# Attention output kept transposed up to the output projection: softmax sums moved by small DMAs, divided on GpSimd, loaded as weights

## The chip, the cores and the metric

One Trainium2 chip, one core of it. The metric is the device time of one execution in microseconds (us). TensorE is called PE here, its weight loads PEld, VectorE DVE, ScalarE ACT, GpSimd POOL, SyncE SP.

## The reference

One transformer layer in fp32 on an input of 4 x 2048 tokens of 256 numbers:

```python
q, k, v = (split_heads(x @ W + b) for W, b in ((Wq, bq), (Wk, bk), (Wv, bv)))   # 16 heads of 16
scores = einsum("bhqd,bhkd->bhqk", q, k) / 4 + slope[h] * (key - query)          # ALiBi
ctx = softmax(scores) @ v                       # back to (B, S, 256)
x = layernorm(x + ctx @ Wo + bo)
# fp4(a): blocks of 16 along the last axis, scale = max|a| / 6, rounded to the FP4 grid
h = silu(fp4(x) @ fp4(w_gate).T) * (fp4(x) @ fp4(w_up).T)      # 704 wide
x = layernorm(x + fp4(h) @ fp4(w_down).T)
```

## The kernel before, in words

Three blocks run one after another, and no engine enters a block before all have left the one ahead. `project_block` makes q, k and v. `attend_block` takes 64 steps: 16 units (a batch and four heads) of 4 steps, each with 512 queries against all 2048 keys. `ffn_block` takes 64 tiles of 128 tokens through the output projection, both layer norms and the FP4 feed-forward part.

**Attention step.** A step has 16 groups of four "ticks" (t = 0 to 63), one tick a head and 128 keys. For each tick PE writes the scores, keys by queries, into one of three PSUM banks called `ring` (L630), and ACT writes their exponential to `probs` (L704). After the four ticks of a group PE runs the four products of the group before, V's 32 columns as weights and probs as the moving side (L561), into `pv_bank`: row 32h + e of it is column e of head h, for 512 queries. Columns 0 to 15 are the values, column 16 is 1.0, so row 32h + 16 is the softmax sum. Between them PE computes the row maxima of the next step (L545), reduced by DVE (L715); four small transposes put the maxima back as rows (`maxt`, L554). POOL copies V for the step after next (L526, L529).

The order is a list written in code (`ring_order`): each entry takes the next of the three banks, and `ring_free` makes PE wait until the entry three places back has been read. One entry a step, `("ctx", 0)` ahead of tick 10, is for the result of the step before: ACT has copied pv_bank to `ctxT` (L684), PE turns it by four 128x128 transposes (L624), DVE takes the reciprocal of the sums and multiplies (L735, L737), and SP stores it to DRAM as tokens by 256 (L483). In step 0 there is no step before: the transposes are skipped, and the entry still takes its place.

All DMAs go out on SP's queue, in order: at the start of a unit ten loads of the next unit's q and k, some 3 MB, and in each step one store of the result and one small move of the maxima (L476).

**Feed-forward tile.** The tiles are pipelined: in round n PE works on tiles n+2 (transposes of the attention output `ctx_in`, L960, copied to `cT` by ACT, L1033), n+1 (output projection, L970), n-1 (transposes of the quantised x, L950, copied by ACT, L1028; gate and up, L936) and n-3 (transposes of h, L986 and L994; down, L1009). ACT's order in a round is: xqT copy, cT copy, first hqT copy (L1038), |x| (L1021), two hqT copies, |h|, silu, and the output of tile n-4 (`out_tile`, L1059).

Of the kernel before, what the change touches and what calls it, by code (L numbers as in the profile page):

```python
# [18 lines left out]
B, S, E = 4, 2048, 256  # L19
# [27 lines left out]
CTX_TICK = HG * 2 + 2  # L47
# [322 lines left out]
def attend_block(nc, io, keep, scratch):  # L370
# [3 lines left out]
    with ExitStack() as ctx:  # L374
# [8 lines left out]
        ctxn = sb("ctxn", [P, QT, HG * D])  # L383
        rden = sb("rden", [P, QT, HG])
# [11 lines left out]
        pv, v_ready, ones_ready = sem("pv_done"), sem("v_ready"), sem("ones_ready")  # L396
        ctx_copied, ctx_tr, ctx_rden = sem("ctx_copied"), sem("ctx_transposed"), sem("ctx_rden")
# [4 lines left out]
        ones = sb("ones", [P, KT, HG, 1])  # L402
# [40 lines left out]
        with nc.Block() as block:  # L443
            @block.sync
            def _(sp):
# [32 lines left out]
                cdst = scratch["ctx"].rearrange("(b c t p) (g e) -> b c g p t e", b=B, c=S // QC, p=P, g=NG)  # L478
# [17 lines left out]
                def four_steps(u, first, last):  # L496

                    if not last:
                        if not first:

                            sp.wait_ge(score, 4 * TICKS * u)
                        load(u + 1, (u + 1) % 2)
                    for i in range(4):
                        it, j = 2 * u + i // 2, i % 2
                        if not (first and i == 0):
                            store_ctx(*((it, 0) if j else (it - 1, 1)))
                        if not (last and i == 3):
                            store_max(*after(it, j))
# [4 lines left out]
                four_steps(UNITS - 1, False, True)  # L513
                store_ctx(LAST, 1)
                sp.wait_ge(ctx_stored, 16 * STEPS)

            @block.gpsimd
            def _(pool):
                for j in range(2):
                    nc.gpsimd.memset(vb[j][:], 0.0).then_inc(v_set, 1)  # L520
                nc.gpsimd.memset(ones[:], 1.0).then_inc(v_set, 1)
                pool.wait_ge(v_set, 3)

                def copy(it, j):

                    nc.gpsimd.tensor_tensor(vb[j][:, :, :, D:D + 1], ones[:], ones[:], ALU.mult).then_inc(ones_ready, 1)  # L526
# [6 lines left out]
                with pool.Fori(1, LAST + 1) as it:  # L533
                    for j in range(2):
                        pool.wait_ge(pv, KT * (2 * it + j - 1))
                        copy(it, j)

            @block.tensor
            def _(pe):
# [25 lines left out]
                def ring_free(n, step, exps, first):  # L565
# [6 lines left out]
                    if what == "score":  # L572
                        pe.wait_ge(exped, exps + (t + 1))
                    elif what == "ctx":
                        if not first:
                            pe.wait_ge(ctx_norm, step)
                    else:
                        pe.wait_ge(m_evac, step + 2)
# [15 lines left out]
                def step_body(it, j, first, last):  # L594
# [15 lines left out]
                    for g in range(KT):  # L610
                        if g == MAX_GROUPS and not no_second and not (isinstance(it, int) and unit(it + 1) == 0):
                            pe.wait_ge(loaded, loads)
                        for h in range(HG):
# [5 lines left out]
                            if t == CTX_TICK and not first:  # L619
                                n = RING_AT["ctx", 0]  # L620
                                ring_free(n, step, exps, first)
                                pe.wait_ge(ctx_copied, step)
                                for i in range(QT):
                                    mm = nc.tensor.transpose(ring[n % 3][:, i * P:(i + 1) * P],  # L624
                                                             ctxT[:, i * P:(i + 1) * P], keep["ident"][:])
                                mm.then_inc(ctx_tr, 1)
# [13 lines left out]
                            elif t == 1:  # L640
                                pe.wait_ge(ones_ready, step + 1)
# [27 lines left out]
                n = RING_AT["ctx", 0]  # L669
                pe.wait_ge(exped, TICKS * STEPS)  # L670
                pe.wait_ge(ctx_copied, STEPS)
                for t in range(QT):
                    mm = nc.tensor.transpose(ring[n % 3][:, t * P:(t + 1) * P], ctxT[:, t * P:(t + 1) * P], keep["ident"][:])
                mm.then_inc(ctx_tr, 1)

            @block.scalar
            def _(act):
# [34 lines left out]
            def _(dve):  # L712
# [16 lines left out]
                def norm_ctx(step, first_store):  # L729

                    a = ring[RING_AT["ctx", 0] % 3][:].rearrange("p (t h e) -> p t h e", t=QT, h=HG)
                    dve.wait_ge(ctx_tr, step + 1)
                    if not first_store:
                        dve.wait_ge(ctx_stored, 16 * step)
                    nc.vector.reciprocal(rden[:], a[:, :, :, D]).then_inc(ctx_rden, 1)  # L735
                    dve.wait_ge(ctx_rden, step + 1)
                    nc.vector.tensor_tensor(ctxn[:].rearrange("p t (h d) -> p t h d", h=HG), a[:, :, :, 0:D],  # L737
                                            rden[:].unsqueeze(3).to_broadcast([P, QT, HG, D]), ALU.mult).then_inc(ctx_norm, 1)

# [5 lines left out]
                at = EARLY + (CTX_TICK + 1) // 2  # L745
# [3 lines left out]
                def step_body(it, j, first, last):  # L749
                    step = held(dve, regs[0], 2 * it + j, STEPS)  # L750
                    slots = held(dve, regs[1], SLOTS * (2 * it + j + 1), SLOTS * STEPS)
                    if last:
                        norm_ctx(step - 1, False)
                        return
                    dve.get_value_cache().nocache = True
                    for n in range(EARLY, SLOTS):
                        if n == at and not first:
                            norm_ctx(step - 1, isinstance(it, int) and step == 1)
# [8 lines left out]
                norm_ctx(STEPS - 1, False)  # L767


def ffn_block(nc, io, keep, scratch):  # L770
# [4 lines left out]
    with ExitStack() as ctx:  # L775
# [7 lines left out]
        cx = sb("ctx_in", [P, 4, E])  # L783
        xn = sb("x_in", [P, 4, E])
        cT, xqT, hqT = sb("cT", [P, 2 * P]), sb("xqT", [P, 2 * P]), sb("hqT", [P, HT * P])
# [19 lines left out]
        names = """c_tr x_tr gate up wo_mm rs2_tie nmean2 nbias2 ha_tr hb_tr down  # L805
                   cT_done xqT_done silu ha_done hb_done
# [33 lines left out]
        with nc.Block() as block:  # L840
            @block.sync
            def _(sp):
                def load(t):
# [10 lines left out]
                def body(v, j):  # L854
                    here, ahead, done = tile(v, j, 0), tile(v, j, 4), tile(v, j, -4)
                    if here and ahead:
                        sp.wait_ge(s["c_tr"], here[0] + 1)
# [72 lines left out]
            def _(pe):  # L930
# [10 lines left out]
                def body(v, j):  # L941
# [10 lines left out]
                    if t := tile(v, j, 2):  # L952
                        n, v2, j2 = t
                        pe.wait_ge(in_loaded[j2], 32 * (v2 + 1))
                        if positive(n - 5):
                            pe.wait_ge(s["ha_done"], n - 5)
                        if positive(n):
                            pe.wait_ge(s["cT_done"], n)
# [3 lines left out]
                    if t := tile(v, j, 1):  # L962
                        n = t[0]
                        pe.wait_ge(s["cT_done"], n + 1)
# [4 lines left out]
                        for k in range(2):  # L969
                            mm = nc.tensor.matmul(OB[:, 0:E], cT[:, k * P:(k + 1) * P], wo[:, k, :], start=k == 0, stop=k == 1)  # L970
# [7 lines left out]
                    if t := tile(v, j, -3):  # L978
                        n = t[0]
                        pe.wait_ge(s["hq_done"], n + 1)  # L980
                        if ahead := tile(v, j, 2):
                            pe.wait_ge(s["cT_done"], ahead[0] + 1)
# [33 lines left out]
            def _(act):  # L1016
# [6 lines left out]
                def body(v, j):  # L1023
# [5 lines left out]
                    if t := tile(v, j, 2):  # L1029
                        act.wait_ge(s["c_tr"], t[0] + 1)  # L1030
                        if positive(t[0]):
                            act.wait_ge(s["wo_mm"], t[0])
                        nc.scalar.copy(cT[:], HB[:, 0:2 * P]).then_inc(s["cT_done"], 1)  # L1033
# [111 lines left out]
def build(nc, io):  # L1145
# [4 lines left out]
        "ctx": nc.dram_tensor("context", (TOK, E), f32, kind="Internal").ap(),  # L1150
# [60 lines left out]
```

## Time and profile before

| | |
|---|---|
| median of 3 runs | 3869.35 us (3868.48 to 3870.16) |
| the profiled execution, its own time | 3868.8 us |
| its span, first to last instruction | 3867.0 us |
| PE, DVE, ACT, POOL busy | 98%, 82%, 69%, 15% of the span |
| projection; attention; feed-forward | to about 185; 186 to 3212; 3212 to 3867 us |

Times in rows are us from the span's start. A matmul or a weight load in fp32 shows as two instructions, and since matmuls overlap, the distance between starts says more than a duration.

### The profile page before, as it was taken

What the parts mean: (1) busy time and instruction counts of PE and PEld (TensorE: products, weight loads), DVE (VectorE), ACT (ScalarE), POOL (GpSimd) and SP (SyncE); (2) the same over time, 40 slices, a digit from 0 to 9 for tenths busy, and PEclk for the clock granted to TensorE, in tenths of its full rate; (3) what the DMA queues carried; (4) which work ended last, traced back from release to release, by engine and by line L of the source; (5) the groups of instructions that cost most, each with busy time, mean ns of one, the idle gap of its engine ahead of it and who ended that gap; (6) DMA issues with size and microseconds to landing.
All of it is one profiled execution on the core that took longest, in us unless ns stands there. A gap on an engine that the chain in (4) does not pass through costs nothing. (4 is left out here: it accounts for less than half of the span.)

```text
span 3867.0 us, 77222 instructions
## 1 busy us (share of the span) xinstructions
PE 3795.1 (98%) x20140; PEld 1462.0 (38%) x20140; DVE 3167.7 (82%) x3808; ACT 2653.3 (69%) x4945; POOL 577.0 (15%) x843
## 2 busy tenths in 40 slices
PE   9889999999999999999999999999999998999998
PEld 5513333333333333333333333333333324777776
DVE  7778888888888888888888888888888855888887
ACT  5537777777777777777777777777777773443333
POOL 0000000000000000000000000000000004777776
PEclk9969999999999999999999999999999999999999
DMA  8730202020202020201102020202020001111110
GB/s 208 185 57 4 37 3 36 4 36 3 36 3 36 3 36 3 36 18 23 27 12 36 3 36 3 36 3 36 3 38 3 3 3 42 39 40 40 41 41 25
DMA packets 103373, 123.90 MB, mean 32 GB/s; under 512 B 42604, under 2 KB 95492, under 8 KB 100252
## 3 DMA queue, kind: packets, MB, share of 16 engines
q1 hardware_dynamic: 103334, 123.41, 16.1%
q8 instruction: 21, 0.34, 0.0%
q14 instruction: 18, 0.15, 0.0%
HBM read 80.91 MB, written 41.94 MB: 32 GB/s over the span
## 5 line engine op out<-in xcount | busy, mean ns | idle before, releaser
L715 DVE TENSOR_REDUCE slot_max<-max_bank 128x1 f32<-128x1024 f32 x2048 | 2416.7, 1219 | 488.9 <-PE max_bank L545 488.8
L704 ACT ACTIVATE probs<-ring 128x512 f32<-128x512 f32 x4096 | 2235.3, 598 | 645.6 <-PE ring L630 590.1
L630 PE MATMUL ring<-q_stack,k_stack 104*128 (+1 forms) x4096 | 1407.8, 382 | 6.4 <-ACT probs L704 6.1
L545 PE MATMUL max_bank<-k_stack,q_stack 102*128 (+1 forms) x4096 | 1238.3, 383 | 27.0 <-DMA k_stack<-k_parts 21.6
L561 PE MATMUL pv_bank<-probs,v_step 128*32 128x512 f32 x8192 | 1091.0, 605 | 0.1
L630 PEld LDWEIGHTS ring<-q_stack,k_stack 104*128 (+1 forms) x4096 | 392.7, 96 | 1247.9 <-issue 843.1
L545 PEld LDWEIGHTS max_bank<-k_stack,q_stack 102*128 (+1 forms) x4096 | 398.0, 98 | 416.6 <-DVE slot_max L715 37.4
L526 POOL TENSOR_TENSOR v_step<-ones 128x64 f32<-128x64 f32 x64 | 19.4, 303 | 2854.6 <-PE pv_bank L561 2854.6
L936 PE MATMUL gu_bank<-gate_up_T,xqT 128*128 128x352 f32 x1024 | 329.1, 465 | 1.6 <-ACT xqT L1028 1.5
L561 PEld LDWEIGHTS pv_bank<-probs,v_step 128*32 128x32 f32 x8192 | 161.1, 108 | 401.5 <-ACT probs L704 365.7
L936 PEld LDWEIGHTS gu_bank<-gate_up_T,xqT 128*128 128x128 f32 x1024 | 185.7, 191 | 98.1 <-ACT xqT L1028 13.5
L1009 PE MATMUL d_bank<-down_T,hqT 128*128 128x256 f32 (+1 forms) x768 | 191.5, 391 | 1.5 <-ACT hqT L1038 1.5
L1059 ACT ACTIVATE out_tile<-z,nbias,rstd 128x256 f32<-128x256 f32 x64 | 38.4, 601 | 185.8 <-POOL nbias L920 185.8
L1009 PEld LDWEIGHTS d_bank<-down_T,hqT 128*128 128x128 f32 (+1 forms) x768 | 141.9, 191 | 50.4 <-issue 21.5
L1038 ACT COPY hqT<-h_bank 128x384 f32<-128x384 f32 x64 | 30.7, 479 | 157.1 <-PE h_bank L986 157.1
L886 POOL TENSOR_TENSOR h_small<-h,rs_tie 128x704 f32<-128x704 f32 x64 | 99.8, 1560 | 6.1 <-POOL rs_tie L896 2.1
L886 POOL TENSOR_TENSOR hq<-h_small,h_scale 128x704 f32<-128x704 f32 x64 | 88.9, 1388 | 5.0 <-DVE h_small L133 5.0
L886 POOL TENSOR_TENSOR xq<-x_small,x_scale 128x256 f32<-128x256 f32 x64 | 79.9, 1248 | 28.9 <-DVE x_small L133 28.9
L680 ACT COPY max_rows<-ring 8x512 bf16<-8x512 bf16 x64 | 36.4, 569 | 61.4 <-PE ring L554 61.4
L883 POOL TENSOR_TENSOR rstd<-var_eps,minus_half 128x1 f32<-128x1 f32 x128 | 70.4, 550 | 10.0
L128 DVE SCALAR_TENSOR_TENSOR x_big<-x_c,x_small 128x256 f32<-128x256 f32 x64 | 50.8, 794 | 25.4 <-ACT x_c L1021 25.4
L970 PE MATMUL o_bank<-wo,cT 128*128 128x256 f32 x256 | 68.1, 390 | 0.0
(100 smaller groups left out, 2013.5 us busy)
## 6 DMA issues: line engine op xcount, KB each, us to landing
k_stack<-k_parts SPq DMA_DIRECT2D x96, 256.0 KB
q_parts<-parts_q SPq DMA_DIRECT2D x64, 192.0 KB, 2.9
k_parts<-parts_k SPq DMA_DIRECT2D x64, 192.0 KB, 3.1
q_stack<-q_parts SPq DMA_DIRECT2D x15, 768.0 KB
xT<-in_xT SPq DMA_DIRECT2D x16, 512.0 KB, 3.7
context<-ctxn SPq DMA_DIRECT2D x64, 128.0 KB, 2.0
ctx_in<-context SPq DMA_DIRECT2D x64, 128.0 KB, 2.1
x_in<-in_x SPq DMA_DIRECT2D x64, 128.0 KB, 2.1
```

The source lines that it names most:

```text
L128: self.nc.vector.scalar_tensor_tensor(self.big, self.c, 1.5, self.small, mybir.AluOpType.max, mybir.AluOpType.add).then_inc(self.done[5], 1)
L545: mm = nc.tensor.matmul(mbank[n % 2][:, i * 512:(i + 1) * 512], qst[0:K_MAX, bass.ds(b + (h * S + qt * P), P)], kst[0:K_MAX, bass.ds(kb + ...
L561: mm = nc.tensor.matmul(pvbank[32 * h:32 * h + 32, :], vb[j][:, g, h, :], probs[:, (HG * g + h) % (2 * HG), :], start=g == 0, stop=g == KT ...
L630: nc.tensor.matmul(ring[n % 3][:], kst[0:K_ALL, bass.ds(keys + (h * S + g * P), P)], qst[0:K_ALL, bass.ds(queries + h * S, QC)], start=Tru ...
L704: nc.scalar.activation(probs[:, t % (2 * HG), :], ring[RING_AT["score", t] % 3][:], ACT.Exp).then_inc(exped, 1)
L715: nc.vector.tensor_reduce(smax[:, n:n + 1], mbank[n % 2][:], axis=AX.X, op=ALU.max).then_inc(mslot, 1)
L883: nc.gpsimd.tensor_tensor(rstd[i][:], ve[i][:], mhalf[:], ALU.pow).then_inc(s[f"rstd{i + 1}"], 1)
L886: return nc.gpsimd.tensor_tensor(out[:].rearrange("p (b w) -> p b w", w=16), q[:].rearrange("p (b w) -> p b w", w=16), sc[:].unsqueeze(2). ...
L936: mm = nc.tensor.matmul(G[:, 2 * which + half, 0:F // 2], xqT[:, k * P:(k + 1) * P], keep["gu"][:, k, which, half * 352:half * 352 + 352], ...
L970: mm = nc.tensor.matmul(OB[:, 0:E], cT[:, k * P:(k + 1) * P], wo[:, k, :], start=k == 0, stop=k == 1)
L1009: mm = nc.tensor.matmul(DB[:, 0:E], hqT[0:w, k * P:(k + 1) * P], keep["down"][0:w, k, :], start=k == 0, stop=k == HT - 1)
L1059: nc.scalar.activation(ot[:, j2 % 2, :], z[:, j2 % 2, :], ACT.Identity, bias=nbias[:], scale=rstd[1][:]).then_inc(s["out_done"], 1)
```

## The change

The result is no longer turned to tokens by columns. V's columns 16 to 31 are all 1.0, so that rows 16 to 31 of each head's 32 hold the sum 16 times. ACT still copies pv_bank to `ctxT`. SP then moves these 16 rows of each head beside the value rows, to `den`, by four DMAs; POOL raises `den` to the power -1 (128x512) and multiplies; SP stores the 16 value rows of each head by four DMAs to a DRAM tensor of 256 rows by 8192 tokens. The feed-forward block loads that as [128 rows, 2, 128 tokens] and uses it as the weights of the output projection; its transposes and ACT's cT copy are gone. The ring keeps its entry, now `("free", 0)`, with nothing in it.

```diff
-            if HG * g + h == CTX_TICK:
-                order.append(("ctx", 0))
+            if HG * g + h == FREE_TICK:
+                order.append(("free", 0))
...
+                def spread_den(it, j):
+                    sp.wait_ge(ctx_copied, 2 * it + j + 1)
+                    for h in range(HG):
+                        sp.dma_start(den[32 * h:32 * h + D, :], ctxT[32 * h + D:32 * h + 2 * D, :]).then_inc(den_loaded, 16)
+
                 def store_ctx(it, j):
                     sp.wait_ge(ctx_norm, 2 * it + j + 1)
...
-                    sp.dma_start(d.rearrange("b c g p t e -> p (b c g t) e"), ctxn[:]).then_inc(ctx_stored, 16)
+                    for h in range(HG):
+                        sp.dma_start(d[:, :, :, h * D:(h + 1) * D, :].rearrange("b c g e t -> (b c g e) t"),
+                                     ctxn[32 * h:32 * h + D, :]).then_inc(ctx_stored, 16)
...
+                def normalise(step, first):
+                    pool.wait_ge(den_loaded, HEAD_DMAS * step + HEAD_DMAS)
+                    if not first:
+                        pool.wait_ge(ctx_stored, HEAD_DMAS * step)
+                    nc.gpsimd.tensor_tensor(rden[:], den[:], mone[:].to_broadcast([P, QC]), ALU.pow).then_inc(inverted, 1)
+                    pool.wait_ge(inverted, step + 1)
+                    nc.gpsimd.tensor_tensor(ctxn[:], ctxT[:], rden[:], ALU.mult).then_inc(ctx_norm, 1)
...
+                with pool.Fori(2, LAST + 1) as it:
                     for j in range(2):
                         pool.wait_ge(pv, KT * (2 * it + j - 1))
+                        normalise(2 * it + j - 2, False)
                         copy(it, j)
+                for j in range(2):
+                    normalise(2 * LAST + j, False)
...
-                            if t == CTX_TICK and not first:
-                                n = RING_AT["ctx", 0]
-                                ring_free(n, step, exps, first)
-                                pe.wait_ge(ctx_copied, step)
-                                for i in range(QT):
-                                    mm = nc.tensor.transpose(ring[n % 3][:, i * P:(i + 1) * P],
-                                                             ctxT[:, i * P:(i + 1) * P], keep["ident"][:])
-                                mm.then_inc(ctx_tr, 1)
...
                 def copy_ctx(step):
                     act.wait_ge(pv, KT * (step + 1))
+                    if not (isinstance(step, int) and step == 0):
+                        act.wait_ge(ctx_norm, step)
                     nc.scalar.copy(ctxT[:], pvbank[:]).then_inc(ctx_copied, 1)
...
-                def norm_ctx(step, first_store):
...
-                    nc.vector.reciprocal(rden[:], a[:, :, :, D]).then_inc(ctx_rden, 1)
...
-                    for dst, src in ((cx, scratch["ctx"]), (xn, io["x"])):
-                        sp.dma_start(dst[:, j2, :], src[bass.ds(n * P, P), :]).then_inc(in_loaded[j2], 16)
+                    sp.dma_start(cx[:, j2], cv[:, :, bass.ds(n * P, P)]).then_inc(in_loaded[j2], 16)
+                    sp.dma_start(xn[:, j2, :], io["x"][bass.ds(n * P, P), :]).then_inc(in_loaded[j2], 16)
...
-                        for k in range(2):
-                            mm = nc.tensor.transpose(HB[:, k * P:(k + 1) * P], cx[:, j2, k * P:(k + 1) * P], ident[:])
-                        mm.then_inc(s["c_tr"], 1)
...
-                            mm = nc.tensor.matmul(OB[:, 0:E], cT[:, k * P:(k + 1) * P], wo[:, k, :], start=k == 0, stop=k == 1)
+                            mm = nc.tensor.matmul(OB[:, 0:E], cx[:, j2, k, :], wo[:, k, :], start=k == 0, stop=k == 1)
...
-                        nc.scalar.copy(cT[:], HB[:, 0:2 * P]).then_inc(s["cT_done"], 1)
```

What stands on PE around tick 10 of a step, before the change; `ring` on the left of an arrow is a score or, with `ctxT`, the transposes:

```order
L561 MATMUL pv_bank<-probs,v_step 32x512 [waits exp_done,ctx_copied]
L561 MATMUL pv_bank<-probs,v_step 32x512 x3
L630 MATMUL ring<-q_stack,k_stack 128x512 [waits exp_done]
L545 MATMUL max_bank<-k_stack,q_stack 128x512 [waits slot_max_done]
L545 MATMUL max_bank<-k_stack,q_stack 128x512
L630 MATMUL ring<-q_stack,k_stack 128x512 [waits exp_done]
L624 MATMUL ring<-ident,ctxT 128x128 [waits ctx_copied,exp_done]
L624 MATMUL ring<-ident,ctxT 128x128 x3
L630 MATMUL ring<-q_stack,k_stack 128x512 [waits exp_done]
```

And after it:

```order
L590 MATMUL pv_bank<-probs,v_step 32x512 [waits exp_done,ctx_copied]
L590 MATMUL pv_bank<-probs,v_step 32x512 x3
L648 MATMUL ring<-q_stack,k_stack 128x512 [waits exp_done]
L574 MATMUL max_bank<-k_stack,q_stack 128x512 [waits slot_max_done]
L574 MATMUL max_bank<-k_stack,q_stack 128x512
L648 MATMUL ring<-q_stack,k_stack 128x512 [waits exp_done] x2
```

The two scores of ticks 9 and 10 now follow each other, and the second of them waits, as before, for the exponential of tick 8, the entry three places back.

POOL in one step of the attention loop, after the change, up to the wait that opens the next step (before it there were only L526, a 128x64 product, and the V copy, L529, in each step):

```order
L549 TENSOR_TENSOR softmax_inverse<-softmax_den,minus_ones 128x512 [waits ctx_stored,den_loaded]
L551 TENSOR_TENSOR ctxn<-ctxT,softmax_inverse 128x512 [waits den_inverted]
L542 ISA x2
L542 COPY v_step<-v_all 128x64x16
L561 REGISTER_ALU
L546 ISA [waits pv_done]
```

The power and the product of the step before stand ahead of the V copy of the step to come.

PE in the feed-forward block, from the transposes of xq to those of hq, before:

```order
L950 MATMUL t_bank<-ident,xq 128x128 [waits f_xqT_done]
L950 MATMUL t_bank<-ident,xq 128x128
...
L960 MATMUL h_bank<-ident,ctx_in 128x128 [waits f_cT_done]
L960 MATMUL h_bank<-ident,ctx_in 128x128
L966 REGISTER_ALU [waits f_cT_done]
L970 MATMUL o_bank<-wo,cT 128x256 [waits f_y1]
L970 MATMUL o_bank<-wo,cT 128x256
L936 MATMUL gu_bank<-gate_up_T,xqT 128x352 [waits f_silu,f_xqT_done]
L936 MATMUL gu_bank<-gate_up_T,xqT 128x352 x3
```

After:

```order
L948 MATMUL t_bank<-ident,xq 128x128 [waits f_xqT_done,f_hb_done,f_xq_done]
L948 MATMUL t_bank<-ident,xq 128x128
L958 MATMUL o_bank<-wo,ctx_in 128x256 [waits f_y1,f_in0]
L958 MATMUL o_bank<-wo,ctx_in 128x256
L934 MATMUL gu_bank<-gate_up_T,xqT 128x352 [waits f_silu,f_xqT_done]
L934 MATMUL gu_bank<-gate_up_T,xqT 128x352 x3
```

Between the xq transposes and gate there is only the output projection now; gate's wait for ACT's copy of xqT stays.

## Rows read from the trace of the kernel before

**Rows 1.** Windows of the trace, attention and feed-forward: us, then each engine's busy time.
```profile
1000.00:3100.00 2100.00, 2100.00 (x11981) 650.82 (x11984) 1757.20 (x1679) 1624.51 (x2995) 58.55 (x90) 1.00 0.12 19
3240.00:3850.00 610.00, 605.92 (x2613) 425.22 (x2612) 523.45 (x1181) 241.23 (x559) 479.02 (x681) 1.00 0.12 38
```

**Rows 2.** Timeline of PE, ticks 8 to 16 of one step.
```profile
2016.11 0.39 PE L630 MATMUL ring<-q_stack,k_stack 104*128 x1
...
2016.99 0.60 PE L624 MATMUL ring<-ident,ctxT 128*128 128x128 f32 x4
2017.43 0.38 PE L630 MATMUL ring<-q_stack,k_stack 104*128 x1
...
2019.39 0.39 PE L630 MATMUL ring<-q_stack,k_stack 104*128 x1
...
2022.22 0.39 PE L630 MATMUL ring<-q_stack,k_stack 104*128 x1
```

**Rows 3.** Timeline of weight loads, ticks 8 to 12 of step 0, without transposes.
```profile
257.48 0.10 PEld L630 LDWEIGHTS ring<-q_stack,k_stack 104*128 104x128 bf16 x1 [0.84 <-ACT probs L704]
...
258.62 0.10 PEld L630 LDWEIGHTS ring<-q_stack,k_stack 104*128 104x128 bf16 x1 [0.59 <-ACT probs L704]
...
260.59 0.10 PEld L630 LDWEIGHTS ring<-q_stack,k_stack 104*128 104x128 bf16 x1 [0.84 <-issue]
```

**Rows 4.** The transposes' line: count, duration in ns min/median/max, first and last start.
```profile
L624 PEld LDWEIGHTS ring<-ident,ctxT x252: 139/141/144, 304.2 to 3172.1; 128*128 128x128 f32 x126
```

**Rows 5.** GpSimd by line: the power, an addition, a product, the V copy.
```profile
L883 POOL TENSOR_TENSOR rstd<-var_eps,minus_half x128: 548/550/554, 3223.2 to 3863.2; 128x1 f32<-128x1 f32 x128
...
L881 POOL TENSOR_TENSOR var_eps<-mean_var,eps x128: 187/194/837, 3222.9 to 3862.9; 128x1 f32<-128x1 f32 x128
...
L906 POOL TENSOR_TENSOR xb<-x_in,bo_all x64: 722/907/912, 3217.5 to 3823.9; 128x256 f32<-128x256 f32 x64
...
L529 POOL COPY v_step<-v_all x64: 1037/1038/1039, 187.9 to 3124.4; 128x1024 f32 x62, 128x1024 f32<-128x1024 f32 x2
```

**Rows 6.** SP's timeline at a unit's start, and landing times of the store.
```profile
1917.18 1.48 SPq L452 DMA_DIRECT2D q_stack<-q_parts  x3
...
1926.62 0.41 SPq L483 DMA_DIRECT2D context<-ctxn  x1
...
DMA to landing us min/median/max: 2.0/2.0/17.4
```

**Rows 7.** Timeline of all engines, end of attention, start of feed-forward.
```profile
3208.06 0.59 ACT L684 COPY ctxT<-pv_bank 128x512 f32<-128x512 f32 x1 [1.19 <-PE pv_bank L561]
...
3209.75 0.42 DVE L737 TENSOR_TENSOR ctxn<-ring,rden 128x256 f32<-128x256 f32 x1
3210.20 0.37 SPq L483 DMA_DIRECT2D context<-ctxn  x1
3212.58 0.10 POOL L871 MEMSET minus_half<- 128x1 f32 x1 [87.14 <-POOLq L443]
```

**Rows 8.** Timeline of one round of feed-forward, all engines.
```profile
3517.37 0.60 ACT L1059 ACTIVATE out_tile<-z,nbias,rstd 128x256 f32<-128x256 f32 x1 [2.99 <-POOL nbias L920]
...
3517.88 0.35 ACT L1028 COPY xqT<-t_bank 128x256 f32<-128x256 f32 x1
...
3518.28 2.07 PEld L936 LDWEIGHTS gu_bank<-gate_up_T,xqT 128*128 128x128 f32 x8 [0.30 <-ACT xqT L1028]
...
3520.75 0.49 PE L986 MATMUL h_bank<-ident,hq 128*128 128x128 f32 x3
...
3521.71 0.42 ACT L1021 ACTIVATE x_c<-x_small 128x256 f32<-128x256 f32 x1
...
3527.01 0.60 ACT L1059 ACTIVATE out_tile<-z,nbias,rstd 128x256 f32<-128x256 f32 x1 [2.92 <-POOL nbias L920]
```

**Rows 9.** Waits in 500 us of feed-forward: total us, times, longest.
```profile
PEld gu_bank L936 <- ACT xqT L1028: 10.1, 40, 0.3
```

**Rows 10.** The chain that ended last, in order of time, one piece.
```profile
3517.30 0.22 PE h_bank L960 x2
```

More of the change, by code:

```diff
@@ L46 @@
 PER_GROUP = SLOTS // KT
-CTX_TICK = HG * 2 + 2
+FREE_TICK = HG * 2 + 2
 MAXT_TICK = HG * 13 + 3
@@ L382, in attend_block @@
         ctxT = sb("ctxT", [P, QC])
-        ctxn = sb("ctxn", [P, QT, HG * D])
-        rden = sb("rden", [P, QT, HG])
+        ctxn = sb("ctxn", [P, QC])
+        den = sb("softmax_den", [P, QC])
+        rden = sb("softmax_inverse", [P, QC])
+        mone = sb("minus_ones", [P, 1])
         smax = sb("slot_max", [P, SLOTS])
@@ L513, in _ @@
                 four_steps(UNITS - 1, False, True)
+                spread_den(LAST, 1)
                 store_ctx(LAST, 1)
-                sp.wait_ge(ctx_stored, 16 * STEPS)
+                sp.wait_ge(ctx_stored, HEAD_DMAS * STEPS)
             @block.gpsimd
@@ L529, in copy @@
                     nc.gpsimd.tensor_copy(vb[j][:, :, :, 0:D], src.rearrange("p t (h d) -> p t h d", h=HG)).then_inc(v_ready, 1)
+                def normalise(step, first):
[5 more added lines that the diff above has]
+                    nc.gpsimd.tensor_tensor(ctxn[:], ctxT[:], rden[:], ALU.mult).then_inc(ctx_norm, 1)
                 for j in range(2):
                     copy(0, j)
-                with pool.Fori(1, LAST + 1) as it:
+                for j in range(2):
+                    pool.wait_ge(pv, KT * (1 + j))
+                    normalise(j, j == 0)
+                    copy(1, j)
+                with pool.Fori(2, LAST + 1) as it:
                     for j in range(2):
                         pool.wait_ge(pv, KT * (2 * it + j - 1))
+                        normalise(2 * it + j - 2, False)
                         copy(it, j)
+                for j in range(2):
+                    normalise(2 * LAST + j, False)
             @block.tensor
@@ L573, in ring_free @@
                         pe.wait_ge(exped, exps + (t + 1))
[L574 to L577, printed above, removed]
+                    elif what == "maxt":
                         pe.wait_ge(m_evac, step + 2)
@@ L668, in _ @@
                 pv_group(TICKS * (STEPS - 1), STEPS - 1, 1, KT - 1)
[L669 to L674, printed above, removed]
             @block.scalar
@@ L727, in finish_max @@
                     nc.vector.tensor_tensor(mparts[:, :, 1, :], negm[:], mparts[:, :, 0, :], ALU.subtract).then_inc(m_lo, 1)
-                def norm_ctx(step, first_store):
[L731 to L734, printed above, removed]
-                    nc.vector.reciprocal(rden[:], a[:, :, :, D]).then_inc(ctx_rden, 1)
-                    dve.wait_ge(ctx_rden, step + 1)
-                    nc.vector.tensor_tensor(ctxn[:].rearrange("p t (h d) -> p t h d", h=HG), a[:, :, :, 0:D],
-                                            rden[:].unsqueeze(3).to_broadcast([P, QT, HG, D]), ALU.mult).then_inc(ctx_norm, 1)
                 for n in range(SLOTS):
@@ L752, in step_body @@
                     if last:
-                        norm_ctx(step - 1, False)
                         return
@@ L756, in step_body @@
                     for n in range(EARLY, SLOTS):
-                        if n == at and not first:
-                            norm_ctx(step - 1, isinstance(it, int) and step == 1)
                         reduce_slot(slots, n)
@@ L782, in ffn_block @@
         eps = sb("eps", [P, 1])
-        cx = sb("ctx_in", [P, 4, E])
+        cx = sb("ctx_in", [P, 4, 2, P])
         xn = sb("x_in", [P, 4, E])
-        cT, xqT, hqT = sb("cT", [P, 2 * P]), sb("xqT", [P, 2 * P]), sb("hqT", [P, HT * P])
+        xqT, hqT = sb("xqT", [P, 2 * P]), sb("hqT", [P, HT * P])
         xb, y, z = sb("xb", [P, E]), sb("y", [P, E]), sb("z", [P, 2, E])
@@ L803, in ffn_block @@
         HB, TB, OB, DB = ps("h_bank", [P, 512]), ps("t_bank", [P, 512]), ps("o_bank", [P, 512]), ps("d_bank", [P, 512])
-        names = """c_tr x_tr gate up wo_mm rs2_tie nmean2 nbias2 ha_tr hb_tr down
-                   cT_done xqT_done silu ha_done hb_done
+        names = """x_tr gate up wo_mm rs2_tie nmean2 nbias2 ha_tr hb_tr down
+                   xqT_done silu ha_done hb_done
                    xb_done ve1 ve2 rstd1 rstd2 xq_done hq_done
@@ L856, in body @@
                     if here and ahead:
-                        sp.wait_ge(s["c_tr"], here[0] + 1)
+                        sp.wait_ge(s["wo_mm"], here[0] + 1)
                         sp.wait_ge(s["xb_done"], here[0] + 1)
@@ L951, in body @@
                         mm.then_inc(s["x_tr"], 1)
-                    if t := tile(v, j, 2):
+                    if t := tile(v, j, 1):
                         n, v2, j2 = t
                         pe.wait_ge(in_loaded[j2], 32 * (v2 + 1))
[L955 to L958, printed above, removed]
-                        for k in range(2):
-                            mm = nc.tensor.transpose(HB[:, k * P:(k + 1) * P], cx[:, j2, k * P:(k + 1) * P], ident[:])
-                        mm.then_inc(s["c_tr"], 1)
-                    if t := tile(v, j, 1):
-                        n = t[0]
-                        pe.wait_ge(s["cT_done"], n + 1)
                         if positive(n):
@@ L980, in body @@
                         pe.wait_ge(s["hq_done"], n + 1)
-                        if ahead := tile(v, j, 2):
-                            pe.wait_ge(s["cT_done"], ahead[0] + 1)
                         if positive(n):
```

28 lines of the change are left out of this document (11 added, 17 removed).

## The prediction, made before the changed kernel ran

> **What bounds the kernel now.** I read the windows first, then the timeline inside one attention step and one feed-forward round, and last the waits.
>
> In attention PE is busy the whole time and DVE 84% and ACT 77% of it [rows 1]. Busy PE alone proves little, so I looked at distances. A plain group of four ticks (4 scores, 4 maxima products, 4 value products) takes 22.22 - 19.39 = 2.83 us, and the group with the transposes 19.39 - 16.11 = 3.28 [rows 2]. So the transposes cost 0.45 us a step and nothing hides them: from the start of the four (16.99) to the next score (17.43) lie 0.44 us. The reader should see that PE sets the pace here and that DVE, ACT and POOL wait for it. The steps are (3172.1 - 304.2) / 62 = 46.26 us apart [rows 4].
>
> In feed-forward PE is busy too (606 of 610 us), but POOL works 479 and DVE 523 [rows 1], and here a loop over several engines closes. I followed one round from ACT's output of one tile to the next: out_tile starts at 3517.37, right behind it ACT copies xqT (3517.88 to 3518.23), PE loads gate's weights at 3518.28, reaches the transposes of hq at 3520.75, ACT has copied these and starts |x| at 3521.71, and over DVE and POOL (xq, the second norm's power, nbias) out_tile starts again at 3527.01, released by POOL [rows 8]. Each link starts within about 0.1 us of the end of the one before. That is 9.64 us a round, and neither the transposes of ctx_in nor the cT copy is a link of it. PE's own work is just as long: in 40 of some 52 rounds (500 / 9.64) gate's weights wait for xqT, 10.1 us in all [rows 9], and in the other 12 PE comes last. Both limits lie on each other.
>
> **The change, part by part.** The sum is made against the profiled execution's own 3868.8 us (span 3867.0); the median of 3869.35 is 0.55 us above it, which is nothing here.
>
> *Transposes in attention (63 in the loop's path, 252 records / 4 [rows 4]).* Taking them out doesn't give 0.45 us. The ring entry stays and stays empty, so tick 10 still needs the bank order, that is the exponential of tick 8. Before, the transposes filled that wait. Step 0 shows what is left, since its entry is empty already: tick 8 at 257.48, tick 10's weights held until 258.62, released by ACT, next group at 260.59: 3.11 us [rows 3]. So 3.28 - 3.11 = 0.17 us a step, 63 x 0.17 = **-10.7 us**. Bounds: -10 to, if nothing waited, 63 x 0.45 = -28. I take the step-0 value, since it is the same order with the same durations.
>
> *DVE's reciprocal and product, POOL's 128x64 product, ACT's extra wait for ctx_norm.* DVE has 16% free, POOL over 95%; the next group after the transposes is a plain 2.83 already [rows 2], so DVE's share costs nothing now: 0. ACT's new wait is for the division of the step before, hidden as long as that takes less than a step (below).
>
> *The new chain, per step.* ctxT copied; SP issues four DMAs of 0.4 us each, landing 2.0 us after issue [rows 6]: 0.2 + 3 x 0.4 + 2.0 = 3.4 us. Then POOL: power of 128x512, X us; a product of 128x512; the V copy 1.04 us [rows 5]. The product: 128x1 takes 0.19 us and an undisturbed 128x256 0.72 [rows 5], so (0.72 - 0.19) / 255 = 2.08 ns a column, 512 columns 1.25 us. Behind POOL's wait for the DMAs stands the V copy of the next step, for which PE waits ahead of its first value products.
>
> X is the unknown. The trace has the power only on one column: 0.55 us, against 0.19 for an addition, so 0.36 us for the first column beyond the fixed cost [rows 5]. Below, X can't be under the plain product: 1.25 us. Above, each column costs what the first does: 512 x 0.36 = 185 us. The nearest row is the power's, but it shows how long one column takes from start to end, not how far columns overlap. I take the middle by ratio, **X = 15 us** (the root of 1.25 x 185), and keep both ends.
>
> *Where X is hidden.* In a plain step: pv_bank is copied about 3.8 us into a step (its last products stand behind the first group of 2.83; the copy takes 0.59 [rows 7]), the sums landed at 7.2, and V must be there at tick 3 of the next, about 1.8 us in: 46.26 + 1.8 - 7.2 - 1.25 - 1.04 leaves 38.6 us. At a unit's start the loads go first: they are issued from 1917.18 on, and a store issued behind them takes up to 17.4 us, 1926.62 + 17.4 = 1944.0 [rows 6]. The four small DMAs will queue behind the same loads. The unit starts at about 1917.8, so V's deadline is 1917.8 + 46.3 + 1.8 = 1965.9, which leaves 1965.9 - 1944.0 - 1.25 - 1.04 - 0.15 = 19.5 us. X = 15 fits both: 0. With no cover it would be 14 unit starts x (X - 19.5).
>
> *The last step.* Nothing hides it. Before: ctxT copied at 3208.65, store issued 3210.20, landed at 3212.2, next block from 3212.58 [rows 7]. After: 3208.65 + 0.1 + 3 x 0.4 + 2.0 + 0.05 = 3212.0 for the sums, then X, 0.05 + 1.25 for the product, and four stores, 3 x 0.4 + 2.0 = 3.2: landed at 3216.5 + X. That is **4.3 + X = +19.3 us**.
>
> *Feed-forward.* PE loses the transposes of ctx_in, 0.22 us a tile in the chain [rows 10], 64 x 0.22 = 14 us at most. But gate still waits for xqT, whose copy stands behind out_tile on ACT, which waits for POOL's nbias: in the 40 of 52 rounds that is unchanged. Only the rounds in which PE came last can win: 64 x 12/52 x 0.22 = 3 us. I take **-2 us**, bounds 0 and -14. The reload of the output as 512-byte pieces is four tiles ahead, over 38 us; hidden, 0.
>
> Sum: -10.7 + 19.3 - 2 = +6.6; 3868.8 + 6.6 = **3875.4 us**. In short: change = X - 8.4.
>
> A rule of the Trainium skill bears on X (GPSIMD Engine Reference, section 7, Performance pitfalls for Q7 kernels): a chain of fp32 operations that depend on each other pays its latency for every element, unless several elements are worked on together. If the power's code is such a chain, X is near the upper bound of 185 and the time that of the POOL rival below; if it is unrolled, X stays below it. No row here shows which.
>
> **Rivals.**
>
> *A. Feed-forward gives back the whole 0.22 us.* For it: PE busy 606 of 610 us and 12 of 52 rounds without the wait [rows 1, 9]. Against: the loop of [rows 8] doesn't contain what is removed. Change = X - 20.4 with the same X: 3863.4 us at X = 15, and faster by over 0.2% from X under 12.7. This is the one that ends on the other side.
>
> *B. POOL becomes the bound.* If X is over 38.6 us a step takes X + 7.7: V copy, last value products, ctxT copy, small DMAs, power, product, V copy again. At X = 185: 64 x (192.7 - 46.3) = +9370, with the last step's X about 13,400 us; at X = 60 64 x 21.4 + 52 = about +1,420. For it: the power's single column is 0.36 us, and POOL has no row that shows a power on many columns faster. Against: an addition goes from 0.19 us for one column to 2 ns for each further one, so columns do overlap there [rows 5]. The page named above speaks for this rival.
>
> *C. The unit starts stall.* X between 19.5 and 38.6: 14 x (X - 19.5) on top of X - 8.4. At X = 24: 63 + 15.6, 3947 us; at X = 30: 4037 us. The point from which it decides is X = 19.5, and it hangs on the small DMAs waiting behind the loads.
>
> **How the numbers follow.** A measurement of this kernel can tell about 0.2%, 7.7 us, from no change. Forecast (pipelined power, hidden but for the last step, feed-forward as it was): 0.60; A: 0.15; B: 0.15; C: 0.10. Within the forecast the change passes +7.7 at X = 16.1 and -7.7 at X = 0.7, below the bound; I give 0.48 to the first side and 0.12 above. A is split by X: 0.10 faster, 0.04 same, 0.01 slower. So faster 0.10, same 0.52, slower 0.12 + 0.01 + 0.15 + 0.10 = 0.38. The range leaves out B and the upper half of C: 0.20. Low: X = 2.5 with A, 3868.8 + 2.5 - 20.4 = 3851; high: C at X = 24, 3947. The forecast's own range, X from 2.5 to 19.5, is 3863 to 3880 us.
>
> **What would show it.** The group of ticks 8 to 11 takes 3.11 us, not 2.83, in every step, with tick 10's weights waiting for ACT. The power's row gives X. POOL has its V copy done before PE asks, so PE never waits for v_step. At unit starts the sums land about 20 us after the others' 3.4. Between the last ctxT copy and the next block's first instruction lie 8.3 + X us, before 3.9. In feed-forward a round still takes about 9.6 us, with more weight loads of gate waiting for xqT and longer. I am wrong in the size if X is not near 15; in the mechanism if PE waits for v_step or ctx_norm, if a round gets shorter by over 0.1 us, or if the ring's empty place costs nothing.

## The result: 1.92 times slower, and the profile after

The changed kernel takes 7428.9 us (median of 4 runs, 7427.8 to 7432.9) against 3868.9 before: a ratio of 1.920, 95% interval 1.918 to 1.923. It was forecast at 3875.4, range 3851 to 3947. Of the four cases, rival B came true in kind, as GpSimd's power is long; what it makes the others wait for is another thing than rival B said. With the measured power of 81.9 us put into it, rival B's own formula gives about 6,710 us, some 715 short.

The page's head and first part, and of its second part the granted clock in 40 slices:

```profile
span 7426.1 us, 76801 instructions
PE 3921.1 (53%) x19756; PEld 1442.9 (19%) x19756; DVE 3142.3 (42%) x3680; ACT 2633.4 (35%) x4881; POOL 5880.0 (79%) x908
...
PEclk9777767777677777677776777776777767777999
```

PE's busy time has hardly grown (3795 before), but it is 53% of a span twice as long. POOL went from 577 us to 5880. Where that is, its line says (line, operation, count, ns min/median/max):

```profile
L549 POOL TENSOR_TENSOR softmax_inverse<-softmax_den,minus_ones x64: 81915/81916/81948, 306.6 to 6687.9; 128x512 f32<-128x512 f32 x64
```

X, for which the prediction took 15 us, is 81.9, and it varies by under 0.04 us over the 64 steps. The product behind it takes 1.26 us, where 1.25 was worked out from the 128x256 row in [rows 5] (L906, which is an addition). The waits from 1000 to 6000 us (total, times, longest) then name who stands still, and it isn't who the prediction said:

```profile
PE ring L648 <- DMA q_stack<-max_rows: 2563.4, 48, 67.4
POOL softmax_inverse L549 <- DMA softmax_den<-ctxT: 852.0, 48, 31.1
```

PE waits for the maxima's rows at the start of a step, never for v_step. One round, from the timeline of all engines:

```profile
3064.34 81.92 POOL L549 TENSOR_TENSOR softmax_inverse<-softmax_den,minus_ones 128x512 f32<-128x512 f32 x1 [30.07 <-DMA softmax_den<-ctxT]
...
3146.33 1.26 POOL L551 TENSOR_TENSOR ctxn<-ctxT,softmax_inverse 128x512 f32<-128x512 f32 x1
...
3147.99 1.89 SPq L492 DMA_DIRECT2D context<-ctxn  x4
3150.19 0.75 SPq L478 DMA_DIRECT2D q_stack<-max_rows  x1
...
3152.46 0.61 PE L648 MATMUL ring<-q_stack,k_stack 104*128 x1 [65.23 <-DMA q_stack<-max_rows]
...
3157.66 0.58 ACT L696 COPY ctxT<-pv_bank 128x512 f32<-128x512 f32 x1 [0.97 <-PE pv_bank L590]
...
3158.27 2.44 SPq L486 DMA_DIRECT2D softmax_den<-ctxT  x4
...
3162.17 81.92 POOL L549 TENSOR_TENSOR softmax_inverse<-softmax_den,minus_ones 128x512 f32<-128x512 f32 x1 [13.60 <-DMA softmax_den<-ctxT]
```

Read it down. SP's queue is in order: the four stores (L492) wait for the division, and the move of the next step's maxima (L478) stands behind them, although the copy that makes them ready (`max_rows`) had long been done: it ran at 3080.28. PE can't begin the step without them. Only in that step do the last value products finish, then ACT copies ctxT, the sums go out, and the next power starts: 3162.17 - 3064.34 = 97.83 us, power + 15.9 (97.1 to 98.5 us in the plain steps from 1000 to 6000 us). At a unit's start the sums land behind the loads (30.07 us of idle instead of 13.60), and the round takes 16.5 us more.

In the account, attention is timed by the ctxT copies and the tail goes to the next block's first instruction:

| | before | after | difference |
|---|---|---|---|
| to the first ctxT copy | 300.9 | 302.0 | +1.1 |
| 63 steps | 2907.2 (46.15 each) | 6380.3 (101.3 each) | +3473.1 |
| last copy to feed-forward | 4.5 | 92.2 | +87.7 |
| feed-forward | 654.4 | 651.6 | -2.8 |

The sum is 3559.1, the difference of the spans. A low clock on PE is a small part of it. While PE works in attention the rows show the clock at the higher of its two levels, 2.4 GHz (granted 1.00, [rows 1]); after 65 us of idling the stretch from 3152.4 to 3158.2 shows 0.62, and the eight value-product records of the first group take 1.45 us where 1.06 was usual. From the first score of a step to ctxT's copy it is 5.2 us here (3152.46 to 3157.66) and 3.2 in the kernel before (2010.31 to 2013.48), so the restart costs at most 2.0 of the 51.6 us that this step grew.

### The profile page after: what moved, and what is told of

Same layout as the page of the kernel before. It is cut to its first block and busy times, and to the rows that moved or that the text cites. A ratio compares the mean times of both kernels' runs of the same rounds, so it can differ in the third digit from the quotient of the medians.

```text
span 7426.1 us, 76801 instructions
## 1 busy us (share of the span) xinstructions
PE 3921.1 (53%) x19756; PEld 1442.9 (19%) x19756; DVE 3142.3 (42%) x3680; ACT 2633.4 (35%) x4881; POOL 5880.0 (79%) x908
## 5 line engine op out<-in xcount | busy, mean ns | idle before, releaser
L549 POOL TENSOR_TENSOR softmax_inverse<-softmax_den,minus_ones 128x512 f32<-128x512 f32 x64 | 5242.7, 81917 | 1191.2 <-DMA softmax_den<-ctxT 1161.3
L648 PE MATMUL ring<-q_stack,k_stack 104*128 (+1 forms) x4096 | 1468.5, 398 | 3298.6 <-DMA q_stack<-max_rows 3282.7
L574 PE MATMUL max_bank<-k_stack,q_stack 102*128 (+1 forms) x4096 | 1299.2, 400 | 27.1 <-DMA k_stack<-k_parts 21.7
L590 PE MATMUL pv_bank<-probs,v_step 128*32 128x512 f32 x8192 | 1126.2, 623 | 0.1
L958 PE MATMUL o_bank<-wo,ctx_in 128*128 128x256 f32 x256 | 68.8, 393 | 147.2 <-DMA wo<-in_wo 146.6
L1114 DVE TENSOR_TENSOR y<-o_bank,xb 128x256 f32<-128x256 f32 x64 | 26.3, 411 | 247.9 <-PE o_bank L958 247.9
L894 POOL TENSOR_TENSOR rs_tie<-h_inverse,tie 128x44 f32<-128x44 f32 x64 | 17.8, 277 | 84.5 <-DVE h_inverse L107 84.5
```

Source lines behind the costliest of these rows:

```text
L549: nc.gpsimd.tensor_tensor(rden[:], den[:], mone[:].to_broadcast([P, QC]), ALU.pow).then_inc(inverted, 1)
L574: mm = nc.tensor.matmul(mbank[n % 2][:, i * 512:(i + 1) * 512], qst[0:K_MAX, bass.ds(b + (h * S + qt * P), P)], kst[0:K_MAX, bass.ds(kb + ...
L590: mm = nc.tensor.matmul(pvbank[32 * h:32 * h + 32, :], vb[j][:, g, h, :], probs[:, (HG * g + h) % (2 * HG), :], start=g == 0, stop=g == KT ...
L648: nc.tensor.matmul(ring[n % 3][:], kst[0:K_ALL, bass.ds(keys + (h * S + g * P), P)], qst[0:K_ALL, bass.ds(queries + h * S, QC)], start=Tru ...
L958: mm = nc.tensor.matmul(OB[:, 0:E], cx[:, j2, k, :], wo[:, k, :], start=k == 0, stop=k == 1)
```

## The experiments

**The power's length alone.** Everything of the change stays, the power becomes a product:

```diff
-nc.gpsimd.tensor_tensor(rden[:], den[:], mone[:].to_broadcast([P, QC]), ALU.pow)
+nc.gpsimd.tensor_tensor(rden[:], den[:], mone[:].to_broadcast([P, QC]), ALU.mult)
```

> The changed kernel with its power (128x512, 81.9 us) replaced by a plain product of the same tiles, about 1.25 us; the sums are then not inverted, so the output is not the reference's. Every wait, DMA and ring entry of the change stays. Theory Q (the power's length does all of it; the other terms of the prediction hold): about 3861 us, that is 0.17 us a step gained in attention, some 3 us at the start of feed-forward, and 5 to 6 us lost behind the last step. Rival D (the eight small DMAs a step, or the waits of the division, cost by themselves): over 3900 us. A step is 46.1 us under Q.

Measured: 3864.6 us, ratio 0.9988 (0.9979 to 0.9997); the product in the power's place takes 1.04 us. Theory Q stands: with a short operation in the power's place, eight small DMAs a step and all the new waits cost nothing that shows. Of the 3559 us all but a few us of the other sign come from the power's length, through what it holds up. A step takes 46.02 us, 0.12 less than before where 0.17 was forecast. Its PE timeline at ticks 8, 10 and 12 answers to [rows 2] and [rows 3]:

```profile
2012.07 0.39 PE L648 MATMUL ring<-q_stack,k_stack 104*128 x1
...
2013.26 0.39 PE L648 MATMUL ring<-q_stack,k_stack 104*128 x1 [0.15 <-ACT probs L716]
...
2015.25 0.39 PE L648 MATMUL ring<-q_stack,k_stack 104*128 x1
```

The group takes 3.18 us against 3.28 with the transposes. Step 0 had said 3.11; in later steps tick 10 comes 1.19 us after tick 8, there 1.14.

**The empty entry moved to tick 12.**

```diff
-FREE_TICK = HG * 2 + 2
+FREE_TICK = HG * 3
```

> As e1_mult, with the ring's empty entry moved from tick 10 to tick 12, right behind a group of value products. If the empty entry makes PE wait for an exponential at tick 10 (theory Q's reading of step 0), the wait is covered there and a step loses another 0.28 us: 63 x 0.28 = 17 us, about 3844 us. If the empty entry costs nothing, or the same anywhere: as e1_mult within 4 us.

Measured: 3842.4 us, ratio 0.9933 (0.992 to 0.9947), 22 us below e1_mult. Both groups that the entry could touch, the one of tick 10 and the one of tick 12, are plain now:

```profile
2043.44 0.39 PE L648 MATMUL ring<-q_stack,k_stack 104*128 x1
...
2046.28 0.39 PE L648 MATMUL ring<-q_stack,k_stack 104*128 x1
...
2049.11 0.39 PE L648 MATMUL ring<-q_stack,k_stack 104*128 x1
```

These are ticks 8, 12 and 16, and the groups take 2.84 and 2.83 us. So the empty entry did cost PE 0.35 us a step (22 / 63), and behind a group of value products, a microsecond of PE work that reads no ring bank, it is free. 17 us had been expected from step 0's row; by this kernel's own 3.18 it is 63 x 0.34 = 21.

**Which loop sets the step.** SP moves the maxima first, then stores:

```diff
                             spread_den(*((it, 0) if j else (it - 1, 1)))
-                            store_ctx(*((it, 0) if j else (it - 1, 1)))
                         if not (last and i == 3):
                             store_max(*after(it, j))
+                        if not (first and i == 0):
+                            store_ctx(*((it, 0) if j else (it - 1, 1)))
```

> The changed kernel with the power kept, and on SP's queue the move of the maxima ahead of the store of the result instead of behind it. Theory Q (a step begins only when its maxima have landed, and their DMA stands behind a store that waits for the division: loop of power + 15.9 us): the loop opens, the V copy behind the division is the next limit, power + 8.7 = 90.6 us instead of 97.8 in a plain step, total about 6975 us. The prediction's rival B (V copy behind the division is the limit already): 7429 us, unchanged within 10.

Measured: 7082.1 us against 7428.9, so the order on SP's queue is worth 347 us, and rival B's loop was not the one that ruled. With the loop over the maxima open, rival B's appears; waits from 1000 to 6000 us:

```profile
PE pv_bank L591 <- POOL v_step L543: 2500.6, 52, 65.9
```

A plain step takes 91.0 us from power to power (90.6 expected). The total is 107 us above the expectation: at a unit's start POOL now waits 28.3 to 30.3 us for the sums (six starts from 985 to 2917 us) instead of 6.8, 22.3 more in the one at 2143 us, where 16.5 was taken over from the old order. Over 14 starts that is some 80 of the 107 us, and the 0.4 us in each plain step most of the rest.

**Half the width.** The power on columns 0 to 255 only, the other 256 queries are not divided; in both orders on SP's queue:

```diff
+WID = 256
...
-                pool.wait_ge(v_set, 4)
+                nc.gpsimd.memset(rden[:], 1.0).then_inc(v_set, 1)
+                pool.wait_ge(v_set, 5)
...
-                    nc.gpsimd.tensor_tensor(rden[:], den[:], mone[:].to_broadcast([P, QC]), ALU.pow).then_inc(inverted, 1)
+                    nc.gpsimd.tensor_tensor(rden[:, 0:WID], den[:, 0:WID], mone[:].to_broadcast([P, WID]), ALU.pow).then_inc(inverted, 1)
```

> The changed kernel with the power on 256 of the 512 columns; the other half of the queries is not divided, so the output is not the reference's. The power should take 0.55 + 255 x 0.159 = 41.2 us. Theory Q (power + 15.9 a step): 57.0 us in a plain step and 16.5 more at a unit's start, total about 4860 us. The prediction's rival B (power + 8.7, so nearly hidden): 49.9 us in a plain step, total about 4300 to 4370 us.

> The power on 256 columns (the other half of the queries is not divided) and the maxima ahead of the store on SP's queue. Theory Q: the loop over the maxima is open, the V copy behind the division limits: 41.2 + 8.7 = 49.9 us in a plain step, 16.5 more at a unit's start, total about 4370 us against 4860 with the old order. Rival B: the order makes no difference, both the same.

Measured: 4816.0 us in the changed kernel's order and 4449.1 with the maxima first. The power takes 41.12 us. With the old order power follows power, in e4_pow256's timeline of POOL, after

```profile
2018.63 41.12 POOL L551 TENSOR_TENSOR softmax_inverse<-softmax_den,minus_ones 128x256 f32<-128x256 f32 x1 [14.07 <-DMA softmax_den<-ctxT]
...
2076.26 41.12 POOL L551 TENSOR_TENSOR softmax_inverse<-softmax_den,minus_ones 128x256 f32<-128x256 f32 x1 [14.19 <-DMA softmax_den<-ctxT]
```

57.6 us. The plain steps from 980 to 2940 us take 56.3 to 57.7 (57.0 expected), and with the maxima first 49.3 to 50.3 (49.9 expected). A power of 41 us is shorter than a step by 5, and still the step grows by 11: the length that fits isn't the step's 46 but 46 less what else is in the loop, about 30 us by the power + 15.9 of the changed kernel. That is an estimate, and no run has a power of that length. The totals are 44 us below and 79 above the expectations, the latter again from the unit starts (22 us more than a plain step and not 16.5); the 44 us are not explained.

**The same division on fewer columns.** Each head's 512 sums lie in one row of ctxT. Moved to 32 rows of 16, all 2048 fill 128x16; the inverse goes to DRAM and comes back 16 times beside the value rows:

```diff
-    sp.dma_start(den[32 * h:32 * h + D, :], ctxT[32 * h + D:32 * h + 2 * D, :]).then_inc(den_loaded, 16)
+    sp.dma_start(sums[32 * h:32 * h + 32, :], ctxT[32 * h + D:32 * h + D + 1, :]).then_inc(den_loaded, 16)
...
+def spread_inverse(it, j):
+    sp.wait_ge(inverted, 2 * it + j + 1)
+    sp.dma_start(invd[:, :], inv[:, :]).then_inc(inv_out, 16)
+    sp.wait_ge(inv_out, 16 * (2 * it + j + 1))
+    for h in range(HG):
+        sp.dma_start(rden[32 * h:32 * h + D, :],
+                     invd[32 * h:32 * h + 32, :].rearrange("p c -> (p c)").partition_broadcast(D)).then_inc(inv_loaded, 16)
...
-nc.gpsimd.tensor_tensor(rden[:], den[:], mone[:].to_broadcast([P, QC]), ALU.pow).then_inc(inverted, 1)
-pool.wait_ge(inverted, step + 1)
+nc.gpsimd.tensor_tensor(inv[:], sums[:], mone[:].to_broadcast([P, HG * QC // P]), ALU.pow).then_inc(inverted, 1)
+pool.wait_ge(inv_loaded, HEAD_DMAS * step + HEAD_DMAS)
```

> The whole computation, the division laid out otherwise: each head's 512 sums are moved from their one row to 32 rows of 16, so the power is 128x16 instead of 128x512; its result goes to DRAM and comes back 16 times beside the value rows. The power should take 0.55 + 15 x 0.159 = 2.9 us. Theory Q: the chain of about 20 us is hidden in each step, and only the last step shows it, some 15 us more than in the kernel before; with -10.7 in attention and -3 at the start of feed-forward about 3870 us. Rival D (small DMAs and waits cost by themselves): over 3900.

Measured: 3871.9 us, ratio 1.0009 (1.0000 to 1.0018). The power's line:

```profile
L562 POOL TENSOR_TENSOR sums_inverse<-sums,minus_ones x64: 2895/2895/2918, 306.3 to 3205.6; 128x16 f32<-128x16 f32 x64
```

81.9 us have become 2.9, the whole computation is done, and the kernel is where it was before the change. From the first to the last ctxT copy 7.8 us are gained, and they go into the last step, which takes 15.9 us from ctxT's copy to the next block (3201.9 to 3217.8) where it took 3.9. Whether another engine could do the division was not tried; DVE's reciprocal of 128x16 took 0.25 us in the kernel before (L735).

> e6_compact with the ring's empty entry at tick 12. If the entry's wait is real: 17 us less than e6_compact, about 3853 us. If not: the same.

Measured: 3850.5 us, ratio 0.9954 (0.994 to 0.9967), 21 us below e6_compact. The entry's wait is there with the true division as well.

**Feed-forward: is out_tile in the loop?** ACT's order:

```diff
                         nc.scalar.copy(xqT[:], TB[:, 0:2 * P]).then_inc(s["xqT_done"], 1)
+                    if t := tile(v, j, -5):
...
+                        nc.scalar.activation(ot[:, j2 % 2, :], z[:, j2 % 2, :], ACT.Identity, bias=nbias[:],
...
-                    if t := tile(v, j, -4):
...
-                        nc.scalar.activation(ot[:, j2 % 2, :], z[:, j2 % 2, :], ACT.Identity, bias=nbias[:],
...
                 over_tiles(act, body)
+                body((TILES + 4) // 4, (TILES + 4) % 4)
```

> e7_compact_slot12 with ACT's out_tile moved behind the xqT copy of the next round. If the feed-forward round is a loop through out_tile, xqT and gate (the prediction's reading), the loop shortens by 0.5 us, and a round falls to PE's own 9.3 or so: 64 x 0.2 = 14 us less than e7, about 3839 us. If PE alone sets the round: no change.

> The kernel before with only ACT's out_tile moved behind the xqT copy of the next round. In the kernel before PE's own work in a round is as long as the loop (both 9.5 us), so opening the loop gives little: 3866 to 3869 us. If the loop alone set the round there: 14 us or more less.

Measured: 3848.0 us, ratio 0.9948 (0.9934 to 0.9962), 2.5 us below e7 where 14 were expected; and 3865.8 us in the kernel before, ratio 0.9995 (0.9986 to 1.0004), no difference that can be told. Taking out_tile from ahead of xqT doesn't make a round shorter: away from the ends of the block out_tile follows out_tile after 9.72 us on average before the move and after it. Even the 2.5 us aren't from there. Of the 2.0 us between the two profiled executions, 1.7 lie ahead of the first ctxT copy (302.5 us in e7, 300.8 in e8), where the two kernels are the same. What keeps the pace stands in e8's chain that ended last, one round of it (start, length):

```profile
3478.78 1.39 POOL hq L897
3480.17 0.15 POOL var_eps L892
...
3480.40 0.56 POOL rstd L894
...
3481.76 0.42 DVE h_inverse L107
...
3482.53 0.44 DVE x_small L112
3482.99 0.42 ACT x_c L1020
3483.44 1.05 DVE x_big L128
...
3486.66 0.84 POOL var_eps L892
...
3488.51 1.39 POOL hq L897
```

PE isn't in it at all: hq, the first norm's power, DVE's quantisation, the second norm, hq again, 9.73 us. The kernel before has the same distance from hq to hq:

```profile
3517.21 1.39 POOL L886 TENSOR_TENSOR hq<-h_small,h_scale 128x704 f32<-128x704 f32 x1
...
3526.93 1.39 POOL L886 TENSOR_TENSOR hq<-h_small,h_scale 128x704 f32<-128x704 f32 x1
```

9.72 us, and so it is in the changed kernel, in e7 and in e9. The loop through gate and out_tile was opened and nothing came of it; the pace from hq to hq is the same in all five. That the loop over POOL and DVE is what keeps it, and the only one left, was read from these rows and not tried.

e8_compact_slot12_act is the fastest kernel here that does the whole computation: 20 us faster than the kernel before. In its trace the way from the first to the last ctxT copy is 29.6 us shorter, the last step 11.9 longer and feed-forward 3.3 shorter.

## Why the prediction was wrong, point by point

**X, the power's length: the step that failed.** It took 15 us, the middle by ratio between 1.25 and 185; it is 81.9. The bounds held, the choice between them didn't. Four widths are now measured, the first of them with the exponent -1/2 of the layer norm (L883) and the others with -1:

| columns | 1 | 16 | 256 | 512 |
|---|---|---|---|---|
| power, us | 0.55 | 2.90 | 41.12 | 81.92 |

From 256 to 512 columns one more column costs 0.159 us, from 1 to 16 0.157: close to a straight line. The first column's 0.36 us above an addition was 2.3 times what each further one costs, not 12 times, as X = 15 assumed (0.36 against 0.029). So the row of the power itself was the near one and was to be weighed far more than an addition's. The argument used against rival B, that an addition goes from 0.19 us to 2 ns a column, was about another operation. It said that columns can overlap and nothing of how far a power's do. The Trainium skill (GPSIMD Engine Reference, section 7, Performance pitfalls for Q7 kernels) had spoken for the slow side, a dependent chain paid for every element; 159 ns a column, 76 times the product's 2.08 ns, fits it in direction, though no run looks into the operation. I gave that side 0.15.

**Rival B's loop: right that POOL's length comes through, wrong by which way.** It was priced at X + 7.7, at 81.9 us 89.6 a step; it was 97.8, and 114.3 at unit starts. With the maxima out of its way that loop took X + 9.1 (91.0 in e3_max_first). The prediction had asked what stands behind POOL's wait (the V copy) and not what stands behind SP's wait for the division: the maxima's move. e3_max_first showed the difference, 347 us. The budget in "Where X is hidden", 38.6 us, rests on the same path. At 41.1 us rival B's price makes a step 2.5 us longer, and e4_pow256 showed 11; by power + 15.9 the budget was about 30 us, an estimate. And ACT's wait for ctx_norm, put at nothing, came up once, ahead of the last ctxT copy: no move of maxima held PE back there, as there is no further step to move them for. From the waits of the whole execution:

```profile
ACT ctxT L696 <- POOL ctxn L551: 49.9, 1, 49.9
```

**Transposes in attention, -10.7.** Measured with the power out of the way: -7.7 over 63 steps in e1_mult, 0.12 a step. The reason (tick 10 waits for an exponential in the empty entry's shadow) is shown by e2_mult_slot12; the size from step 0 was 0.07 us a group too good.

**DMAs and waits at nothing.** Right while what stands behind them is short: e1_mult. With the long power they were the path, as said above.

**Unit starts.** Right in kind, the sums do land behind the loads, up to 19.8 us after issue. A start took 16.5 us more than a plain step in the old order (the one at 3064 us) and about 22 in the new.

**The last step, 4.3 + X.** Measured 87.7; with X = 81.9 that is 5.8 + X. The sums went out later than thought, as the stores of the step before stood ahead of them on SP's queue:

```profile
6682.28 1.71 SPq L492 DMA_DIRECT2D context<-ctxn  x4
6682.34 0.59 ACT L696 COPY ctxT<-pv_bank 128x512 f32<-128x512 f32 x1 [49.89 <-POOL ctxn L551]
6684.03 2.41 SPq L486 DMA_DIRECT2D softmax_den<-ctxT  x4
6687.87 81.92 POOL L549 TENSOR_TENSOR softmax_inverse<-softmax_den,minus_ones 128x512 f32<-128x512 f32 x1 [5.62 <-DMA softmax_den<-ctxT]
```

The first goes out 1.1 us behind the end of the copy and not 0.1, which is 1.0 of the 1.5 us missing; another 0.6 is the small DMAs' issue and landing, 2.41 us for four where 1.6 was taken from a store to DRAM. The rest of the tail is 0.1 shorter.

**Feed-forward, -2.** Measured -2.8, near in size but by luck, since it isn't where it was forecast: from the first to the last out_tile it is 599.5 us against 599.7 before, and the gain is in the filling of the pipeline (49.3 us from the block's first instruction to the first out_tile, 51.9 before). The two lines, of the kernel before and of the changed one:

```profile
L1059 ACT ACTIVATE out_tile<-z,nbias,rstd x64: 598/600/606, 3264.5 to 3864.2; 128x256 f32<-128x256 f32 x64
```

```profile
L1040 ACT ACTIVATE out_tile<-z,nbias,rstd x64: 597/601/602, 6823.8 to 7423.3; 128x256 f32<-128x256 f32 x64
```

Rival A is refuted by them. PE's 0.22 us a tile came back as waiting for xqT, 24 us in 500 where [rows 9] had 10 (waits from 6900 to 7400 us):

```profile
PEld gu_bank L934 <- ACT xqT L1014: 24.0, 52, 1.1
```

The links of [rows 8] are there, but the prediction took their loop for the only one beside PE's own work. Opened in e8 and e9, it left the round at 9.72 us, the distance from hq to hq in all kernels. And 9.64 was one of two lengths: rounds of 9.64 and 9.80 us take turns, before and after the change alike.

## What to carry to other kernels

An operation seen only on one column has a price per column that nobody knows, and if the sum hangs on it, its own row counts for more than that of a cheap operation on the same engine; it is better to lay the data out so that few columns are needed, here 128x16 for 128x512, than to hope that the length is hidden. Whenever a wait is put into an in-order queue, list what stands behind it there, DMAs of other chains too: the small move of the maxima decided this case's loop, and 347 us hung on its place. And a resource entry that stays in a rotation without use still costs its wait; put it where the waiting engine has long work that doesn't need the resource.

## What the runs showed of the hardware that I had not expected

GpSimd's power with a tensor of exponents takes 0.159 us for each further column of 128 rows, from 16 to 256 as from 256 to 512, while an addition or product of two tensors takes about 2.1 ns. Four DMAs from SBUF to SBUF of 16 rows by 2 KB each take SP 2.4 us to issue and four stores of the same size to DRAM 1.7 to 1.9. A small DMA issued behind some 3 MB of loads on the same queue lands after up to 19.8 us instead of 2.0.
